# Two layers of attention and feed-forward: feeds and similarities of the product-key layer as three products of rounded parts, and layer-1 values made in another setup

### What is the reference?

```python
def _L0_ffn_ref(hidden_states, Wq, keys, down_embed, up_embed, Wg, Wu, Wd):
    # HEADS = 4, NUM_KEYS = 128, TOPK = 8, 2048 experts, INTER = 512
    q = (hidden_states @ Wq.T).reshape(b, t, 2, HEADS, RDIM // 2)
    q = jnp.transpose(q, (2, 0, 1, 3, 4))
    sim = jnp.einsum('pbthn,hkpn->pbthk', q, keys)
    sx, ix = jax.lax.top_k(sim[0], TOPK)
    sy, iy = jax.lax.top_k(sim[1], TOPK)
...
    scores, pk = jax.lax.top_k(all_scores, TOPK)
    indices = jnp.take_along_axis(all_indices, pk, axis=-1)
    w = jnp.einsum('btd,bthkd->bthk', hidden_states, down_embed[indices])
    w = jax.nn.silu(w) * jax.nn.softmax(scores, axis=-1)
    experts_states = jnp.einsum('bthk,bthkd->btd', w, up_embed[indices])
    mlp = jax.nn.silu(hidden_states @ Wg.T) * (hidden_states @ Wu.T) @ Wd.T
    return mlp + experts_states

def _L1_xattn_ref(values, keys, query, fm_w, fm_b, fc_w, fc_b):
    v, k, q = (_feature_map(x, fm_w, fm_b) for x in (v, k, q))   # exp(z), exp(-z)
    scores = jnp.einsum('nqhd,nkhd->nhqk', q, k) / jnp.sqrt(jnp.float32(EMBED))
    attn = jax.nn.softmax(scores, axis=-1)
    out = jnp.einsum('nhql,nlhd->nqhd', attn, v).reshape(N, S, HEADS * EXP_DIM)
    return out @ fc_w.T + fc_b

x = x + _L0_xattn_ref(_layernorm(x), ctx_1024, ...)
x = x + _L0_ffn_ref(_layernorm(x), ...)
x = x + _L1_xattn_ref(ctx_1024, ctx_1024, _layernorm(x), ...)
x = x + _L1_ffn_ref(_layernorm(x), ...)      # 64 experts, top 8, and a shared one
```

### What was edited?

The similarities, the feeds and the product for the last expert use three fp32r products each: high x high, high x low, low x high. The high parts come from a rounding copy, the low parts from a subtraction. The weights are split by the Pool beside the first attention, in 6 pieces of 512 columns, at tiles 8 to 13; the normalized tokens and the folded similarity weights are split in the setup ahead of the layer, which now loads its fold weights itself, when it starts. The values of the second attention are made in a1q. Buffers move accordingly.

```diff
+def split_matmul(matmul, out, lhs, rhs):
+    (lhs_hi, lhs_lo), (rhs_hi, rhs_lo) = lhs, rhs
+    matmul(out, lhs_hi, rhs_hi, start=True, stop=False)
+    matmul(out, lhs_hi, rhs_lo, start=False, stop=False)
+    return matmul(out, lhs_lo, rhs_hi, start=False, stop=True)
+
+class Splits:
+    COLS = dict(wgT=INTER, wuT=INTER, downT=EXPERTS)
+    RAWS = 3
...
+    def pool_part(self, pool, i):
+        nc = self.nc
+        pool.wait_ge(self.raw_loaded[i % self.RAWS], 16 * (i // self.RAWS + 1))
+        name, first = self.parts[i]
+        raw = self.raw[:, i % self.RAWS, :]
+        hi, lo = (t[name][:, first:first + 512] for t in (self.hi, self.lo))
+        nc.gpsimd.tensor_copy(hi, raw).then_inc(self.hi_ready, 1)
+        pool.wait_ge(self.hi_ready, i + 1)
+        nc.gpsimd.tensor_tensor(lo, raw, hi.bitcast(F32), ALU.subtract).then_inc(self.split_done, 1)
...
-def feature_values(nc, x, stats, xnT, ident, eps, layer1, value, early, sim_w):
+def product_key_setup(nc, io, x, stats, ident, eps, splits, xn):
...
+        @block.sync
+        def _(sp):
+            fold.load(sp)
         @block.vector
         def _(dve):
-            norm.vector(dve)
-            for t in DVE_BANKS:
-                keep(dve, nc.vector.tensor_copy, t)
+            def rest(g):
+                dve.wait_ge(hi_kept, g + 1)
+                nc.vector.tensor_tensor(xn[1][:, group(g)], banks[g][:, :], xn[0][:, group(g)].bitcast(F32), ALU.subtract)
+            norm.vector_moments(dve)
+            for t in range(TILES):
+                norm.vector_scale(t)
+                if t % 4 == 3 and t >= 11:
+                    rest(t // 4 - 2)
+            for p in range(2):
+                dve.wait_ge(sims_hi, p + 1)
+                nc.vector.tensor_tensor(splits.sim_lo[:, p, :], sim_banks[p][:, :], splits.sim_hi[:, p, :].bitcast(F32), ALU.subtract)
+            rest(2)
+            rest(3)
         @block.tensor
         def _(pe):
-            early.wait(pe, "sims")
+            pe.wait_ge(fold.loaded, 32)
...
 def feature_attention(...):
             @block.vector
             def _(dve):
...
                 norm.vector(dve)
+                for t in range(BY_ACT, VALUE_BANKS):
+                    keep_value(dve, nc.vector.tensor_copy, t).then_inc(dve_kept, 1)
                 early.wait(dve, "output")
                 dve.wait_ge(norm.xn_ready, 4)
                 nc.vector.tensor_tensor(x[:, :, :], x[:, :, :], fcb[:, :].unsqueeze(1).broadcast_to([P, TILES, D]), ALU.add)
...
+                for t in range(BY_ACT):
+                    values(t)
                 for g in range(BATCH):
                     norm.tensor_group(pe, g)
                     if g:
                         products(g - 1)
+                        values(BY_ACT + g - 1)
                 products(BATCH - 1)
+                for t in range(BY_ACT + BATCH - 1, VALUE_BANKS):
+                    values(t)
...
 def product_key_ffn(...):
-                    last = nc.tensor.matmul(sim_bank[bank][:, :], xnT[:, P * n:P * n + P], sim_w[:, bank, :], start=True, stop=True)
+                    last = split_matmul(matmul, sim_bank[bank][:, :], [t[:, P * n:P * n + P] for t in xn], (splits.sim_hi[:, bank, :], splits.sim_lo[:, bank, :]))
...
-                    last = nc.tensor.matmul(feed_bank[turn % 2][:, PAIR_T * j:PAIR_T * j + PAIR_T], w[:, P * c:P * c + P],
-                                            xnT[:, PAIR_T * pair:PAIR_T * pair + PAIR_T], start=True, stop=True)
+                    last = split_matmul(matmul, feed_bank[turn % 2][:, PAIR_T * j:PAIR_T * j + PAIR_T], splits.get(w, slice(P * c, P * c + P)),
+                                        [t[:, PAIR_T * pair:PAIR_T * pair + PAIR_T] for t in xn])
...
-                last = nc.tensor.matmul(out_bank[:, n:n + 1], xnT[:, P * n:P * n + P], downT[:, EXPERTS - 1:EXPERTS], start=True, stop=True)
+                last = split_matmul(matmul, out_bank[:, 2 * n:2 * n + 2], [t[:, P * n:P * n + P] for t in xn], splits.get("downT", slice(EXPERTS - 2, EXPERTS)))
```

More of the change, by code:

```diff
@@ L144, in scalar_keep_group, with attention @@
         self.nc.scalar.activation(self.xnT[:, 512 * g:512 * g + 512], self.banks[g % 2][:, :], ACT.Copy).then_inc(self.kept, 1)
-def attention(nc, m, stack, x, stats, queries, ident, keyT, key_stride, value, pieces, beside=None):
+def attention(nc, m, stack, x, stats, queries, ident, keyT, key_stride, value, pieces, beside=None, splits=None):
     BANKS = len(BANK_HEADS)
@@ L165, in attention @@
     block = stack.enter_context(nc.Block())
+    if splits:
+        @block.sync
+        def _(sp):
+            splits.load(sp, m)
     def by_head(columns):
@@ L186, in _ @@
             if beside:
-                beside(n)
+                beside(pool, n)
     @block.tensor
@@ L314 @@
         features=dict(fm=[P, 8], fb=[P, 1], by8=[P, 16], sign=[P, 1], by16=[P, 8]),
-        sims=dict(ffn_wq=[P, SIM_HEADS, D], keysT=[P, SIM_HEADS, SUBKEYS]),
         output=dict(fcT=[P, 2, D], fcb=[P, D]),
-        ffn=dict(wgT=[P, INTER], wuT=[P, INTER], wdT=[P, INTER // P, D], downT=[P, EXPERTS], up=[P, E_CHUNKS, D], up_last=[P, D]),
+        ffn=dict(wdT=[P, INTER // P, D], up=[P, E_CHUNKS, D], up_last=[P, D]),
         gating=dict(gate_w=[P, MOE_E], bias=[P, MOE_E]))
@@ L335, with __init__, get, load @@
 FEATURE_CHUNKS = 2
+def split_matmul(matmul, out, lhs, rhs):
[6 more added lines that the diff above has]
+    RAWS = 3
+    def __init__(self, nc, m, io):
+        self.nc, self.io = nc, io
+        self.hi, self.lo = ({name: m.sb(f"{name}_{part}", [P, cols], F32R) for name, cols in self.COLS.items()} for part in ("hi", "lo"))
+        self.sim_hi, self.sim_lo = (m.sb(f"sim_{part}", [P, 2, SIM_HEADS * SUBKEYS], F32R) for part in ("hi", "lo"))
+        self.raw_loaded = [m.sem(f"raw{i}_loaded") for i in range(self.RAWS)]
+        self.hi_ready, self.split_done = m.sem("hi_ready"), m.sem("split_done")
+        self.parts = [(name, at) for name, cols in self.COLS.items() for at in range(0, cols, 512)]
+    def get(self, name, at):
+        return self.hi[name][:, at], self.lo[name][:, at]
+    def load(self, sp, m):
+        self.raw = m.sb("raw", [P, self.RAWS, 512])
+        for i, (name, first) in enumerate(self.parts):
+            if i >= self.RAWS:
+                sp.wait_ge(self.split_done, i - self.RAWS + 1)
+            sp.dma_start(self.raw[:, i % self.RAWS, :], self.io[name][:, first:first + 512]).then_inc(self.raw_loaded[i % self.RAWS], 16)
+    def pool_part(self, pool, i):
[7 more added lines that the diff above has]
+        nc.gpsimd.tensor_tensor(lo, raw, hi.bitcast(F32), ALU.subtract).then_inc(self.split_done, 1)
@@ L338, with __init__, load @@
+class Fold:
+    def __init__(self, m, io):
+        self.wq, self.keysT = m.sb("wq", [P, SIM_HEADS, D]), m.sb("keysT", [P, SIM_HEADS, SUBKEYS])
+        self.io, self.loaded = io, m.sem("loaded")
+    def load(self, sp):
+        sp.dma_start(self.wq[:, :, :], self.io["ffn_wq"]).then_inc(self.loaded, 16)
+        sp.dma_start(self.keysT[:, :, :], self.io["keysT"]).then_inc(self.loaded, 16)
 class Layer1:
     PIECES = BATCH * FEATURE_CHUNKS
-    def __init__(self, m, early, features):
-        self.early, self.features = early, features
+    def __init__(self, m, early):
+        self.early = early
@@ L405, in _ @@
             sp.dma_start(ident[:, :], io["ident"]).then_inc(ident_loaded, 16)
-            early.load(sp, ("sims", "output", "ffn", "gating"))
+            early.load(sp, ("output", "ffn", "gating"))
         @block.gpsimd
@@ L535, in _, with dense_attention @@
                 nc.vector.tensor_copy(value[:, 4 * D * t:4 * D * t + 4 * D], banks[t % NB][:, :]).then_inc(dve_turned, 1)
-def dense_attention(nc, io, x, stats, xnT, ident, eps, minus_half, ctxT, early, layer1):
+def dense_attention(nc, io, x, stats, ident, eps, minus_half, ctxT, early, layer1, splits):
     with ExitStack() as keep:
         mk = Memory(nc, keep, "a0")
+        xnT = mk.sb("xnT", [P, TOKENS])
+        layer1.features = mk.sb("features", [P, FEATURE_CHUNKS, CTX])
         keyT = mk.sb("keyT", [P, BATCH * ALL_KEYS])
@@ L547, in dense_attention, with beside @@
             pieces = [(bank, 0, KEYS * heads, 0, KEYS * first) for bank, (first, heads) in enumerate(BANK_HEADS)]
-            def beside(n):
+            def beside(pool, n):
                 if n < layer1.PIECES:
                     layer1.spread_key(nc.gpsimd.tensor_tensor, n)
-            attention(nc, m, stack, x, stats, xnT[:, :].unsqueeze(1), ident, keyT, ALL_KEYS, value, pieces, beside)
-def feature_values(nc, x, stats, xnT, ident, eps, layer1, value, early, sim_w):
+                elif n - layer1.PIECES < len(splits.parts):
+                    splits.pool_part(pool, n - layer1.PIECES)
@@ L558, in feature_values @@
+            attention(nc, m, stack, x, stats, xnT[:, :].unsqueeze(1), ident, keyT, ALL_KEYS, value, pieces, beside, splits)
+def product_key_setup(nc, io, x, stats, ident, eps, splits, xn):
```

(77 more changed lines are left out.)

### What did one profiled run look like?

One profiled execution on the slowest core, in us unless ns is written; L12 is line 12 of the kernel. 1 busy time (PEld: TensorE's weight loads), 2 busy tenths in 40 slices (PEclk: granted clock), 3 DMA queues, 4 the chain that ended last, 5 costly groups with the idle time before them and its releaser, 6 DMA issues. The chain is left out here.

```text
span 829.1 us, 13368 instructions
## 1 busy us (share of the span) xinstructions
PE 778.3 (94%) x4480; PEld 648.2 (78%) x4480; DVE 679.4 (82%) x1813; ACT 466.8 (56%) x1069; POOL 155.7 (19%) x171
## 2 busy tenths in 40 slices
PE   6889999799999999998778999979999999999997
PEld 4657888579889889888646888868888888888886
DVE  2778884678878888797258887789999999999998
ACT  4588874543444444442069886626666666666664
POOL 1166440220110100100005344001111110101010
PEclk9989999989999999999999999989999999999999
DMA  9100000165555645646000000117666767676762
GB/s 298 47 1 1 1 1 1 58 172 165 152 141 172 168 119 172 171 140 193 12 2 1 1 1 1 39 24 171 151 164 137 167 142 165 149 157 144 164 144 79
DMA packets 64724, 86.83 MB, mean 105 GB/s; under 512 B 38544, under 2 KB 48528, under 8 KB 58256
## 3 DMA queue, kind: packets, MB, share of 16 engines
q1 hardware_dynamic: 63648, 85.28, 39.8%
q10 hardware_dynamic: 1008, 0.70, 0.3%
HBM read 65.51 MB, written 20.45 MB: 104 GB/s over the span
## 5 line engine op out<-in xcount | busy, mean ns | idle before, releaser
L1349 ACT ACTIVATE f1e_hid_hi<-f1e_hid 128x512 fp32r<-128x512 f32 x132 | 83.4, 632 | 46.5 <-DVE f1e_hid L1430 44.0
L1434 DVE TENSOR_TENSOR f1e_hid_lo<-f1e_hid,f1e_hid_hi 128x512 fp32r<-128x512 f32 x132 | 100.1, 758 | 3.5 <-ACT f1e_hid_hi L1349 3.4
L1342 ACT ACTIVATE f1e_gate<-f1e_g 128x512 f32<-128x512 f32 x130 | 77.4, 596 | 38.5 <-PE f1e_g L1234 35.2
L1430 DVE TENSOR_TENSOR f1e_hid<-f1e_scaled,f1e_u 128x512 f32<-128x512 f32 x128 | 88.0, 687 | 4.5
L1420 DVE TENSOR_TENSOR f1e_scaled<-f1e_gate,f1e_comb 128x512 f32<-128x512 f32 x128 | 90.1, 704 | 1.5 <-ACT f1e_gate L1342 1.3
L1225 POOL TENSOR_TENSOR f1e_w_lo<-f1e_raw,f1e_w_hi 128x384 fp32r<-128x384 f32 x32 | 33.2, 1039 | 246.5 <-ACT f1e_w_hi L1332 246.5
L1023 DVE TENSOR_TENSOR f0t_mixed<-f0t_act_w,f0t_weight 128x512 f32<-128x512 f32 x64 | 42.5, 683 | 39.7 <-PE f0t_weight L816 39.7
L878 ACT ACTIVATE f0t_act_w<-f0t_feed 128x512 f32<-128x512 f32 x64 | 38.0, 597 | 61.7 <-PE f0t_feed L797 61.7
L816 PE MATMUL f0t_weight<-f0t_row_in,f0t_key_in 128*128 128x128 f32 x512 | 66.5, 280 | 6.6 <-DMA f0t_row_in<-slot_rows 6.6
L816 PEld LDWEIGHTS f0t_weight<-f0t_row_in,f0t_key_in 128*128 128x128 f32 x512 | 64.1, 196 | 9.9 <-DMA f0t_row_in<-slot_rows 8.1
L797 PE MATMUL f0t_feed<-main_xnT,early_downT 128*128 128x256 f32 x256 | 62.7, 393 | 5.0 <-ACT f0t_act_w L878 5.0
(11 more groups left out here) (233 smaller groups left out, 1755.6 us busy)
## 6 DMA issues: line engine op xcount, KB each, us to landing
f1e_comb<-comb_rows SPq DMA_DIRECT2D x62, 512.0 KB, 6.3
slot_keys<-f0t_key_out SPq DMA_DIRECT2D x16, 1024.0 KB, 3.9
f1e_raw<-in_pairs SPq DMA_DIRECT2D x32, 192.0 KB, 6.5
slot_rows<-f0t_row_out SPq DMA_DIRECT2D x16, 128.0 KB, 3.7
f0t_row_in<-slot_rows SPq DMA_DIRECT2D x128, 16.0 KB, 3.6
main_x<-in_x SPq DMA_DIRECT2D x1, 1024.0 KB, 7.6
early_downT<-in_downT SPq DMA_DIRECT2D x1, 1024.0 KB, 8.3
early_up<-in_up SPq DMA_DIRECT2D x1, 1024.0 KB, 9.7
```

What stands on the lines that cost most here:

```text
L1342: nc.scalar.activation(gate_of(n), banks_of(n)[0][:, :], ACT.Silu).then_inc(silu_ready, 1)
L1349: nc.scalar.activation(hid_hi[:, n % RING, :], hid[:, n % RING, :], ACT.Copy).then_inc(hi_ready, 1)
L1430: nc.vector.tensor_tensor(hid[:, n % RING, :], gated, banks_of(n)[1][:, :], ALU.mult).then_inc(hid_ready, 1)
L1434: nc.vector.tensor_tensor(hid_lo[:, n % RING, :], hid[:, n % RING, :], hid_hi[:, n % RING, :].bitcast(F32), ALU.subtract).then_inc(lo_read ...
```

### What were the times without the change?

| | before |
|---|---|
| time, median of 3 | 829.24 us |
| profiled execution: time, span | 830.93 us, 829.1 us |
| granted TensorE clock, mean | 0.981 |
| PE busy | 778.3 us (94%), 4480 records |
| DVE busy | 679.4 us (82%) |
| ACT busy | 466.8 us (56%) |
| POOL busy | 155.7 us (19%) |
| f0t_feed products with downT (L797) | 62.7 us in 256 records |

### What was predicted before the run?

TensorE was taken to set the pace, with a memory round trip close behind. The terms summed as 829.2 - 8.5 - 2 - 1 + 6 = 823.7 us; predicted 824 us, range 815 to 831 us.

### Did it help?

Run time went up by 0.70%.

The kernel after takes 835.38 us (median of 20 runs, 830.63 to 838.14), the one before 829.52 us (20 runs). The ratio is 1.0070, with an interval of 1.0057 to 1.0082: 0.7% slower, outside the predicted 815 to 831 us.

The account below looks back on a forecast made before the run.

Parts of the forecast that it names:

- the second setup: Second setup: values added to an already filled TensorE, bias addition (2.29 us) coming after the last value copy: plus 6 us.
- the start of the layer: Start of the product-key layer: twelve feed steps before the first weighing give about 2 us.
- The first setup: First setup: values leave, but split subtractions and late fold-weight load fill most of the space: minus 1 us.
- The tile loop: Product-key tiles: 14.5 us a tile estimated, 0.6 us less over 14 tiles: minus 8.5 us.
- a loop of key store, reload and the first half of a tile's work: Two-tile memory round trip: only 0.86 us of the saving, similarities and first three feed steps, lies inside.
- The feeds: Twelve feed products a tile: about 0.45 us each becomes 0.36 us for three rounded ones, saving about 1.0 us.
- The strongest slower way: Round trip takes the tiles' whole gain while the second setup still pays 7 us: about 834 us.

### Why was the prediction wrong?

**The main cause.** The kernel is 0.7% slower because the values of the second attention are made in the second setup. With the values moved there and nothing else changed, the kernel before took 833.92 us against 828.27 (ratio 1.0074); the whole change gives 1.0070. With the values left out entirely, the split kernel took 829.69 us against 828.31 (1.0007): without the values there is no loss. The second setup grew from 16.01 to 23.62 us. The split was to pay for this and more, and in total it is worth nothing. The step of the prediction that failed by most is the start of the layer: -2 us in the sum, +4.0 measured. That is 6.0 of the 9.2 us between the predicted -5.5 and the +3.7 of the two profiled executions.

**The second setup, predicted +6 us.** The mechanism was right and the size short: +7.6 us. The values open and close the stage, and the 2.28 us bias addition, hidden before, ends it. With the addition put ahead of the copies the setup fell to 21.45 us.

**The first setup, predicted -1 us.** It is 0.3 us shorter in the trace. That the split would fill what the values left was right: without the split the setup fell from 13.50 to 7.88 us, with it to 13.24. What the prediction did not ask is whether the values cost anything there. They cost little. Moving them alone shortened the first setup by 5.6 us and lengthened the second by 7.6, and the total rose by 5.65, so about 2 us came back. Leaving them out of both setups shortened the first by 5.3 us and left the time where it was (ratio 1.0005, interval 0.9979 to 1.0032), though up to 2.2 us of that may be the price of the constants that the Pool wrote in their place. So the move paid nearly the whole second setup. Where the rest of the 5.3 to 5.6 us went stays open: it lies in entries of 1 to 2 us, no larger than the scatter of single executions.

**The start of the layer, predicted -2 us.** It became 4.0 us longer; this step failed in sign. The prediction took full pace for granted. The granted clock fell to 0.53 in 140 to 145 us, after TensorE had waited 4.39 us for fold weights that are now loaded late. It came back for 3 us and fell again after a wait of 2.58 us for the last subtractions, and stood at 0.50 from 150 to 165 us. With TensorE kept busy through the setup the start took 3.2 us less, and the clock stayed at 1.00 until 150 us. It then fell in the middle of the 48 last-expert products, which the split had made out of 16; what set off this fall is not shown. In the total that kernel took 832.65 us (ratio 1.0054 against 1.0070), a gain within the two intervals.

**The tile loop, predicted -8.5 us for 14 tiles.** The size held: 15.05 us a tile became 14.59, -6.0 us over 13 periods and -2.1 us at the end of the layer, though that last entry is as large as its scatter. The reason held only in part, and the size owes something to luck. The prediction had TensorE's own work fall by 1.35 us to 13.8 us a tile, and a loop of key store, reload and the first half of a tile's work hold the pace at 14.5. Measured in one tile, the twelve feed products took 4.84 us instead of 5.36 and the similarities 1.47 instead of 1.72, so TensorE's work fell by 0.8 us, to some 14.3. The feeds are the term that was mis-sized: 0.5 us saved and not 1.0. The wait for slots added 0.3 us a tile to that. The loop itself is real: with two thirds of the products of the late feeds left out, which lie beside it, no tile was gained, and TensorE's waits for slots rose from 8.6 to 20.5 us. The kernel even lost 12 us, as the clock fell at each of the seven waits of 1.9 us or more. The Trainium skill describes this in "TensorE: Matmul & The Clock Gate", section "HAM oscillation — how this bites in real kernels": a matmul kernel whose bursts of work are shorter than the DMA waits between them falls back to the lower clock at every wait. The trace agrees on the falls (0.75 in 265 to 270 us, with a wait of 3.08 us) and differs on the bursts, which were much longer than the waits: TensorE's previous wait for slots had ended at 236 us.

**The split by itself.** The prediction's terms of -8.5 and -2 us were its gain. It came to nothing: the two kernels with the values in the second setup, plain and split, stand at 1.0074 and 1.0070, the two without values at 1.0005 and 1.0007. In the traces of the first pair the split made the first setup and the start of the layer together 10.4 us longer (57.6 against 47.2 us), and the loop and the end of the layer 10.6 us shorter.

**The strongest slower way.** It named 834 us, close to the 835.38 measured, and the right stage, the second setup with 7 us. But it had the loop lose its gain, and the loop kept it; the start lost it. So its number was near by luck.

### What carries over to other kernels?

Before work is moved from one stage to another, price both ends: in a stage where the moved work fills gaps it may be worth little, and in one where its copies and additions come last it costs its full length. Where an engine's work sits beside a memory round trip that sets the pace, only the work inside the loop shortens it, and a lighter TensorE can even lose its clock. Price a cheaper product by the length of the whole step in which it will run, not by the distance between two products in a row. When a load is postponed to the start of a stage, look at what the first wait for it does to the clock of the work that follows.

### What did the runs show of the hardware that was not expected?

Less TensorE work made a kernel slower: two thirds of the products of the late feeds left out took 847.31 us instead of 835.38, with the mean granted clock down from 0.970 to 0.954 in the profiled executions.

A TensorE that is shown busy without a break can lose its clock. In the kernel with the filled setup, products of two columns, 0.11 us apart, followed 1.46 us of products of 512 columns at full clock; the clock fell about 2.9 us after the first of them, with no wait between. Before the change, 32 records of one column, 3.63 us long, had run at 1.00 throughout. The runs do not show what makes the difference.
